# Sinkhorn and LSTM in one kernel: where the low weights are formed, one program for two, and TensorE's order in a step

**Trace summary.** One profiled execution on the slowest core, in us unless ns is written; L12 is line 12 of the kernel. 1 busy time (PEld: TensorE's weight loads), 2 busy tenths in 40 slices (PEclk: granted clock), 3 DMA queues, 4 the chain that ended last, 5 costly groups with the idle time before them and its releaser, 6 DMA issues.

```text
span 1609.2 us, 33486 instructions
## 1 busy us (share of the span) xinstructions
PE 1456.9 (91%) x11845; PEld 1017.5 (63%) x11845; DVE 1045.9 (65%) x2530; ACT 635.2 (39%) x1721; POOL 251.1 (16%) x376
## 2 busy tenths in 40 slices
PE   3699999999499999989999999999999999888886
PEld 3544444444267766767888888887777777655554
DVE  7766666666477777776555555556777777655555
ACT  7701110111245444444333333334555555444443
POOL 0011111111202222241101010101111111111111
PEclk9799999999699999999999999999999999999999
DMA  5011111111878887877777777777899996665663
GB/s 222 21 41 52 52 41 50 52 52 39 320 295 305 302 302 290 305 293 275 274 274 278 272 279 269 280 273 257 319 309 300 308 303 229 205 210 205 218 210 126
DMA packets 103089, 350.41 MB, mean 218 GB/s; under 512 B 11534, under 2 KB 13590, under 8 KB 77456
## 3 DMA queue, kind: packets, MB, share of 16 engines
q1 hardware_dynamic: 103056, 350.02, 61.0%
HBM read 191.91 MB, written 157.29 MB: 217 GB/s over the span
## 4 chain that ended last, share of the span: by engine, by line
PE 55%; DVE 9%; DMA 5%; issue 3%; ACT 1%; SPq 1%; DVEq 0%; ACTq 0%
PE z L1453 26%; PE z L1441 7%; PE z L1442 7%; PE z L1449 7%; DMA e_step<-e_scratch 4%; PE z L1436 3%; DVE gates L1170 2%; PE p_b L1430 2%; DVE gates L1168 2%; PE p_s L1430 2%; DVE ht L1187 1%; DVE z_old L1152 1%; DVE h L1180 1%; ACT gates L1025 1%; DVE z_old L1145 1%
## 5 line engine op out<-in xcount | busy, mean ns | idle before, releaser
L1453 PE MATMUL z<-weights,ht 128*128 128x512 f32 x1904 | 496.2, 404 | 36.7 <-DVE ht L1187 31.0
L1453 PEld LDWEIGHTS z<-weights,ht 128*128 128x128 f32 x1904 | 344.4, 189 | 133.2 <-DVE ht L1187 43.8
L1025 ACT ACTIVATE gates<-z_old 128x384 f32<-128x384 f32 x304 | 157.0, 517 | 304.8 <-DVE z_old L1152 245.9
L1152 DVE TENSOR_TENSOR z_old<-z,z_old 128x512 f32<-128x512 f32 x176 | 112.4, 684 | 176.5 <-PE z L1453 176.5
L1441 PE MATMUL z<-lows,xt 128*128 128x512 f32 x512 | 205.7, 402 | 0.1
L1442 PE MATMUL z<-weights,xt 128*128 128x512 f32 x512 | 200.5, 392 | 0.0
L535 PE MATMUL z<-k_part,u_parts 128*3 128x512 bf16 x2976 | 169.5, 379 | 1.4 <-ACT turned L334 1.4
L547 PE MATMUL z<-turned,v_parts 128*3 128x512 bf16 x2976 | 169.2, 379 | 0.0
L1030 ACT ACTIVATE gates<-cell 128x256 f32<-128x256 f32 x240 | 99.8, 416 | 118.1 <-DVE cell L1175 118.0
L955 POOL TENSOR_TENSOR g_new<-g_old,ht 128x512 f32<-128x512 f32 x54 | 70.2, 1300 | 482.1 <-PE z L1453 482.1
L1436 PE MATMUL z<-weights,xt 128*128 128x512 f32 x496 | 119.8, 394 | 11.6 <-DVE z_old L1145 11.6
(11 more groups left out here) (150 smaller groups left out, 1827.6 us busy)
## 6 DMA issues: line engine op xcount, KB each, us to landing
z_old<-z_scratch SPq DMA_DIRECT2D x88, 1024.0 KB, 4.9
z_scratch<-z_old SPq DMA_DIRECT2D x64, 1024.0 KB, 4.7
z_scratch<-w_raw SPq DMA_DIRECT2D x24, 1024.0 KB, 10.8
g_old<-g_scratch SPq DMA_DIRECT2D x88, 256.0 KB, 3.1
xt_scratch<-xt SPq DMA_DIRECT2D x32, 512.0 KB, 4.9
g_scratch<-g_new SPq DMA_DIRECT2D x56, 256.0 KB, 2.2
turned<-in_x_dram SPq DMA_DIRECT2D x8, 1024.0 KB, 12.1
e_step<-in_x_dram SPq DMA_DIRECT2D x32, 256.0 KB, 2.8
```

What stands on the lines that cost most here:

```text
L1025: nc.scalar.activation(gates[:, b, 0:3, :], opened[:, 0:3, :], ACT.Sigmoid)
L1152: dve.tensor_tensor(z_old[:, j, b, :, :], bank(b), z_old[:, j, b, :, :], ALU.add).then_inc(ph.pre_ready, 1)
L1453: last = pe.matmul(z[:, b, :], ht[:, j, k, :], columns(wh_hi, k, b), start=(starts and k == 0), stop=(k == HB - 1))
```

**Starting point.**

| what | before |
|---|---|
| median of 3 runs | 1607.51 us (1606.31 to 1611.25) |
| the profiled execution's own time | 1611.0 us |
| span of its profile | 1609.2 us |
| busy: TensorE, its weight loads, VectorE, ScalarE, GpSimd | 91%, 63%, 65%, 39%, 16% |
| granted TensorE clock, mean | 0.978 |
| DMA | 350.41 MB, mean 218 GB/s |
| chain that ended last | PE 55%, DVE 9%, DMA 5%, issue 3% |

**Task.**

```python
def _sinkhorn(M, r, c):                      # M = x (2, 2048, 512), r (2, 2048), c (2, 512)
    K = jnp.exp(-M / MU)                     # MU = 0.1
    K = K / jnp.maximum(K.sum(axis=(-2, -1), keepdims=True), EPS)
    r_, c_ = r[..., None], c[..., None]
    def step(carry, _):
        u, u_prev, v = carry
        diff = jnp.sqrt(jnp.sum((u - u_prev) ** 2, axis=-1))
        active = jnp.max(diff) > TOL         # 1e-9
        v_new = c_ / jnp.maximum(jnp.einsum('bnm,bnk->bmk', K, u), EPS)
        u_new = r_ / jnp.maximum(jnp.einsum('bnm,bmk->bnk', K, v_new), EPS)
        ...
    (u, _, v), _ = jax.lax.scan(step, (r_, jnp.ones_like(r_), jnp.zeros_like(c_)), None, length=31)
    return u * K * jnp.swapaxes(v, -2, -1)

def _lstm(x, h0, Wx, Wh, b):                 # 512 inputs, 512 states, Wx and Wh (512, 2048)
    xz = jnp.einsum('ntd,dk->ntk', x, Wx) + b
    def step(carry, xz_t):
        prev_h, prev_c = carry
        ai, af, ao, ag = jnp.split(xz_t + prev_h @ Wh, 4, axis=1)
        next_c = sigmoid(af) * prev_c + sigmoid(ai) * tanh(ag)
        next_h = sigmoid(ao) * tanh(next_c)
        return (next_h, next_c), next_h
    _, hs = jax.lax.scan(step, (h0, jnp.zeros_like(h0)), jnp.swapaxes(xz, 0, 1))
    return jnp.swapaxes(hs, 0, 1)

x = x + _sinkhorn(x, fside_BxS_0, cond_1024)
x = x + _lstm(x, cond_1024, Wx, Wh, b)
```

**Change tried.** There is one program with one block in place of two. The raw weights are loaded once, on ScalarE's queue: Wx after the last product with K's first half, then two steps of x and the bias (one transfer in place of four), then Wh. The raw weights stay where they are loaded, and GpSimd forms the low weights from them, 16 pieces in the first pass and 16 in the second; the second load of the weights is gone. In the first and third pass TensorE turns the first half of h ahead of the last bank of the work for the next step, and `recur_all` takes the banks in another order. VectorE forms the second half of h ahead of `form_p`; its early `form_p` calls, its `decide` in the iterations and its adds in the repeated steps change places. The semaphores of the iterations are cleared in the second pass. In the diff the indentation is that of each engine's own code.

```diff
 # SyncE
-    for b in range(B):
-        sp.wait_ge(w_done[b], ITERS + 1)
-    for j in range(2):
-        sp.dma_start(x_step[:, j, :], x_v[:, j, :]).then_inc(x_in[j], 16)
-    for k in range(KC + HB):
-        w = wx_v[k] if k < KC else wh_v[k - KC]
-        sp.dma_start(w_raw[:, k, :], w).then_inc(w_in[k], 16)
-    for done in solved_with:          # end of the first block; second block below
-        sp.sem_clear(done)
...
-    for g in range(4):
-        sp.dma_start(bias_row[:, :, g, :], bias[g * H:(g + 1) * H].rearrange("(b j) -> b j", b=HB)
-                     .partition_broadcast(P)).then_inc(bias_in, 16)
     def keep_x1(s):
...
-        if s % 4 == 3:
-            k = s // 4
-            w = wx_v[k] if k < KC else wh_v[k - KC]
-            sp.dma_start(low_raw[:, 4 * k:4 * k + 4, :].rearrange("p g m -> p (g m)"), w) \
-                .then_inc(piece_in[k % 2], 16)
...
         sp.wait_ge(second.g_summed, s + 1)
+        if s == 0:
+            for done in solved_with:
+                sp.sem_clear(done)
 # GpSimd
-    with pool.Fori(0, (KC + HB) // 2 - 1) as i:
-        for n in range(2):
-            pool.wait_ge(piece_in[n], 16 * i + 16)
-            for m in range(4):
-                form_x1(8 * i + 4 * n + m + 8, 4 * i + 2 * n + m // 2 + 4, m % 2,
-                        4 * (8 * i + 4 * n + m + 8) - 11)
-                form_lo(2 * i + n, m)
...
+    with pool.Fori(2, 2 + KC) as i:
+        four_x1(i, -11, 8)            # form_x1 four times, each with one form_lo
+    with pool.Fori(2 + KC, L // 4) as i:
+        four_x1(i, -11)
...
+    def sum_and_low(s, i, j):         # second pass
+        sum_g(second, s, i, j, None)
+        form_lo(s - 2 + 4 * KC)
+    steps(pool, 2, 2 + 4 * HB, sum_and_low)
 # ScalarE
+    def load_w(k):
+        w = wx_v[k] if k < KC else wh_v[k - KC]
+        nc.scalar.dma_start(w_raw[:, k, :], w).then_inc(chunk_in[k], 16)
+    act.wait_ge(w_done[0], ITERS + 1)
+    for k in range(KC):
+        load_w(k)
+    act.wait_ge(w_done[1], ITERS + 1)
+    for j in range(2):
+        nc.scalar.dma_start(x_step[:, j, :], x_v[:, j, :]).then_inc(x_in[j], 16)
+    nc.scalar.dma_start(bias_row[:], bias.partition_broadcast(P)).then_inc(bias_in, 16)
+    for k in range(KC, KC + HB):
+        load_w(k)
 # VectorE
     def iteration(it, par):
         add_parts(w_sums, 0, 0, it, w_done, w_turned, w_summed)
-        decide(it, par)
         form_v(it, 0)
+        decide(it, par)
...
-    for k in range(1, KC + HB, 2):
+    for k in range(1, KC, 2):
         round_w(k)
-        if k == 3:
-            form_p(2, 1, 0)
-            form_p(3, 1, 1)
     split_x(0, 0)
...
     def first_cells(s, i, j, more, before):
...
         update_cell(first, s, 1)
+        form_h(first, s, 1)
         if more:
             form_p(s + 4, i + 2, j)
-        form_h(first, s, 1)
...
-    first_cells(0, 0, 0, True, c_start)
+    first_cells(0, 0, 0, False, c_start)
+    form_p(2, 1, 0)
+    round_w(KC + 1)
+    form_p(3, 1, 1)
+    round_w(KC + 3)
+    form_p(4, 2, 0)
...
     def again_step(s, i, j, last=False, before=cell):
         add_old(again, s, i, j, 2, 2)
-        scale_cell(again, s, 0, before)
         add_old(again, s, i, j, 3, 2)
+        scale_cell(again, s, 0, before)
 # TensorE
     def iteration(it, par):
         form_w(it, par, 0, {})
-        form_w(it, par, 1, {6: lambda: add_dif(it), 7: lambda: add_w(it, 0)})
+        form_w(it, par, 1, {7: lambda: add_w(it, 0), 10: lambda: add_dif(it)})
...
     def recur_all(ph, s, j, turn_first, by_pe=HB, free=None, turn_after=0):
-        def first_half(b):
-            if b >= by_pe:
+        def half(q, b):
+            if q == 0 and b >= by_pe:
                 free(b)
-            recur(ph, j, 0, b, starts=b >= by_pe)
+            recur(ph, j, q, b, starts=q == 0 and b >= by_pe)
         pe.wait_ge(ph.ht_ready, ht_count(s, 0))
-        for b in range(HB - 1):
-            first_half(b)
+        for b in range(2):
+            half(0, b)
             if b == turn_after:
                 turn_first()
         pe.wait_ge(ph.ht_ready, ht_count(s, 1))
-        recur(ph, j, 1, 0)
-        recur(ph, j, 1, 1)
-        first_half(HB - 1)
-        recur(ph, j, 1, 2)
-        recur(ph, j, 1, 3)
+        half(1, 0)
+        half(1, 1)
+        for b in range(2, HB):
+            half(0, b)
+            half(1, b)
...
     def first_ahead(s, j, xt=True):
         pe.wait_ge(first.xt_hi_ready, s + 2)
         for b in range(HB):
+            if b == HB - 1:
+                turn_h(first, 0, first.h_ready, 2 * s + 1)
             project_hi(s + 1, 1 - j, b)
-        turn_h(first, 0, first.h_ready, 2 * s + 1)
         if xt:
             turn_x(s + 2, j)
...
     def third_ahead(s, j, free, count, h_from, h_count):
         pe.wait_ge(third.g_rounded, s + 1)
         for b in range(HB):
+            if b == HB - 1:
+                turn_h(third, 0, h_from, h_count + 1)
             add_lo(j, b, free, count + b + 1)
-        turn_h(third, 0, h_from, h_count + 1)
```

More of the change, by code:

```diff
@@ L103, in sinkhorn_lstm @@
         with ExitStack() as mem:
[L104 to L113, removed]
+            sb("k_part_home", [P, B * S * PARTS * M // 2 - (KC + HB) * G4 - 4 * M - G4], F32, mem)
             turned = sb("turned", [P, NC, LC * PARTS * KC * P], BF16, mem)
@@ L159, in sinkhorn_lstm @@
             ring = [bank[:, :].bitcast(BF16) for bank in (p_a, p_b, p_s, p_v)]
-            small = (p_a, p_b)
-            w_cols = [bank[:, 0:KC] for bank in small]
+            small_banks = (p_a, p_b)
+            w_cols = [bank[:, 0:KC] for bank in small_banks]
             dif_all = p_s[:, 0:B]
@@ L165, in sinkhorn_lstm, with solved, each @@
             row_u = p_s[:, 64:64 + L]
[L167 to L183, removed]
+        with ExitStack() as early:
+            solved_with = []
+            def solved(name):
+                solved_with.append(sem(name, early))
+                return solved_with[-1]
+            def each(name, count=B):
+                return [solved(f"{name}{n}") for n in range(count)]
+            small_in = solved("small_in")
+            zeroed = solved("zeroed")
+            ident_ready = solved("ident_ready")
+            exp_ready = solved("exp_ready")
+            first_ready = solved("first_ready")
+            rest_ready = solved("rest_ready")
+            second_ready = solved("second_ready")
+            third_ready = solved("third_ready")
+            bank_turned = solved("bank_turned")
+            kept_by_act = solved("kept_by_act")
+            kept_by_dve = solved("kept_by_dve")
+            summed = solved("summed")
+            totalled = solved("totalled")
+            scaled = solved("scaled")
+            c_turned_ready = solved("c_turned_ready")
+            prepared = solved("prepared")
             w_done = each("w_done")
@@ new lines, in next_e, with keep_xt, load_xt @@
+                        def next_e(s):
+                            j = s % 2
+                            sp.wait_ge(x1_ready, s - 1)
+                            sp.dma_start(e_step[:, j, :], e_dram[s]).then_inc(e_in[j], 16)
+                        def keep_xt(s):
+                            sp.wait_ge(first.xt_lo_ready, s + 1)
+                            sp.dma_start(xt_dram[s], xt[:, s % 2, :, :, :].rearrange("p i k j -> p (i k j)").bitcast(F32)).then_inc(first.xt_out[s % 2], 16)
+                        def load_xt(s, j):
+                            for i, part in enumerate((x_step, e_step)):
+                                sp.dma_start(part[:, j, :], xt_dram[s][:, i * M:(i + 1) * M]).then_inc(second.xt_in[j], 16)
@@ new lines, in _ @@
+                        keep_x1(0)
+                        next_e(2)
+                        next_x(2)
+                        keep_x1(1)
+                        next_e(3)
+                        for s in range(L):
+                            if s + 3 < L:
+                                next_x(s + 3)
+                            if s + 2 < L:
+                                keep_x1(s + 2)
+                            if s + 4 < L:
+                                next_e(s + 4)
+                            if s == 0:
+                                keep_xt(0)
+                            if s + 1 < L:
+                                keep_xt(s + 1)
+                            first_stores(s)
+                            if s >= L - 2:
+                                j = s % 2
+                                sp.wait_ge(first.xt_out[j], 8 * L)
+                                sp.wait_ge(first.x1_out[j], 8 * L)
+                                sp.wait_ge(first.x_turned, s + 1)
+                                load_xt(j, j)
+                                sp.wait_ge(first.g_out[j], 16)
+                                load_g(second, g_dram, j, j)
+                                if s == L - 1:
+                                    shift_cell(second, first, L)
+                                sp.wait_ge(first.gates_ready, 4 * s + 4)
```

(146 more changed lines are left out.)

2175 lines of the change are left out of this document (1016 added, 1159 removed).

**Effect.** Faster: a run takes 1.5% less time than it did.

The changed kernel takes 1583.21 us (median of 4 runs, 1582.08 to 1585.01) against 1607.2 us of before in the same session: a ratio of 0.9847, 95% interval 0.9827 to 0.9867. The forecast was 1588 us, range 1572 to 1602.

What follows compares the result with a forecast made beforehand. The prediction took the transfer-bound passage into the first LSTM pass, and that pass's steps alternating between the h recurrence and a late transfer, as bounds: -11 - 30 + 21 = -20 us, so 1588 us, range 1572 to 1602.

Steps and rivals of the forecast that it cites:

- The passage: From the Sinkhorn iterations to the first LSTM pass: earlier weight loads, one bias transfer and one program gain 11 us.
- the iterations stay as they are: Sinkhorn iterations ahead of the first pass: claimed unchanged by the change.
- The second loads: First pass: removing the 1 MB weight load every fourth step, behind which e lands late, gains 30 us.
- TensorE's new order in the first pass: First pass: turning h ahead of the last bank lengthens each step by 0.7 us, 21 us lost.
- The reason: First pass: TensorE waits for h, the last bank delays the next step, and no work follows the second turn.
- TensorE's new order in the third pass: Third pass: loses some 5 us in the same way as the first pass.
- The repeated steps: Repeated steps behind the third pass: VectorE's new order gains as much as the third pass loses, some 5 us.

**Why the sum came out, and which of its steps missed.**

The change takes 24 us off (1607.2 to 1583.2), where 20 were forecast. **The main cause is a pair of large effects in the first pass that partly cancel, beside a shorter passage into it.** Without TensorE's new order the first pass takes 264.9 us instead of 293.6, 28.7 less, most of it (24.2) from the second loads of the weights that are gone; TensorE's new order gives 20.9 of this back; and the passage from the iterations to the first pass is 10.8 us shorter. By the spans, the passage gives 10.8 us, the first pass 7.8, the repeated steps 5.9, the third pass 2.0 and the second 0.5, together 27.0 of the profiled span.

1. *The passage, forecast 11 us, from earlier loads, one bias transfer, one program and a later place of two loads of e.* Measured 10.8 us. The step missed in its parts: it held that the iterations stay as they are, and they ended some 3 us earlier (one took 10.67 us instead of 10.75); the wait of 5.25 us at the block's end is gone, and so are the 8.77 us in which SyncE's queue issued the bias ahead of its first store of x; the first bias adds came 18.4 us earlier. Of that much was given back: GpSimd waited 13.95 us for the late multiplication of e for step 2, and behind such waits TensorE's mean granted clock was 0.59 for 10 us, mostly the lower of its two levels (1.2 and 2.4 GHz), so that twelve matmuls took 4.98 us that take 3.01 in a later step. The passage was read from the two traces and not tested by a run, and it is known to about 1 us: the same instructions ended 1.2 us earlier in another run.

2. *The second loads, forecast 30 us, the whole excess of the first pass over 8.76 us a step.* The kernel before without them took 1585.0 us, its first pass 269.4 instead of 293.6 us: 24.2 us. The term was oversized because all excess was put down to one wait, that for e behind a load. Near the end of the pass GpSimd formed its last five low pieces in a row, and VectorE's products took 1.4 to 1.5 us instead of 0.42, which made a step of 13.0 us. The change forms one piece in a step and so has no such step. With the loads gone, this changed and VectorE's order new, but TensorE's order as before, the pass takes 264.9 us, 28.7 less: the sum of the term was nearly right, its one cause was not. How the last 4.5 us divide between the spread pieces and VectorE's order was not measured.

   What a load costs also depends on who stands behind the late transfer. Behind a load, e lands 8.7 us after its issue, in the kernel before and in the changed kernel with the loads put back. With its multiplication ahead of h in VectorE's program, the loads cost 24.2 us in the pass; with h moved ahead of it in the kernel before, 14.8 us (284.2 less the same 269.4, which was measured with e ahead); put back into the changed kernel, where the steps are longer besides, 10.2 us. So "removed loads" and "new order" cannot be credited apart by one number.

3. *TensorE's new order in the first pass, forecast 0.7 us a step, 21 us lost.* With the order put back the kernel took 1559.1 us, the pass 264.9 instead of 285.8 us: 20.9 us, as forecast. The reason held for most of it. In the kernel before h was ready at 640.77 us and the projections ended at 641.17, so TensorE, turning ahead of the last bank, waits 0.51 us for h, and the last bank's 1.17 us then stand between the turn and the recurrence; without work behind the second turn it waits 0.70 us for the result instead of 0.43; and the last bank ends later, so the fourth add waits 0.21 us. The parts do not add: against 8.76 us the turn alone makes 9.05, the bank order alone 9.24, both 9.36; that each hides waits of the other is an inference from these lengths. One part was not forecast: where GpSimd forms a low piece, VectorE's first product of the step takes 0.73 us instead of 0.42, and the step 9.67 us instead of 9.36. With the new banks alone that product takes 0.42 to 0.56 us, and the step 9.24 either way. So the 0.7 us a step that came out are 0.6 in the steps without low weights and 0.9 in those with them, and that their mean met the forecast is in part luck.

4. *TensorE's new order in the third pass, forecast to lose 5 us as in the first.* This step failed: the pass became 2.0 us shorter, 8.51 us a step instead of 8.59. The bank order did cost 0.2 to 0.3 us (8.33 with the old banks and the new turn, 8.90 with the new banks and the old turn). But there the turn gains 0.26 to 0.39 us. The timelines show how. The turn starts 0.06 us behind the end of h, where it stood behind the last bank and started 0.46 us behind it (1198.95 less 1198.89, 1210.60 less 1210.14). TensorE begins to load the recurrence's weights 1.12 us behind the end of h (1200.01 less 1198.89), where it was 1.36 (1211.50 less 1210.14). The third pass turns no x between the last bank and the recurrence, so the last bank's products with the low weights fill the time in which VectorE takes the turned half, and the recurrence no longer waits 0.76 us for it. In the first pass the turn of x already filled most of that time. The forecast carried the loss over without checking what stood in that gap.

5. *The repeated steps, forecast a gain of 5 us from VectorE's order.* Measured 5.9 us. VectorE's order alone brings 8.66 to 8.24 us a step; TensorE's bank order beside it takes 0.18 us back, to 8.42.

The forecast thus had most of the mechanism and the size of the large loss, and the sum of the passage. It was wrong on the iterations and on the loads as the sole cause, where other terms made up for it by luck, and on the sign in the third pass: its 7 us (5 lost in the forecast, 2.0 gained) are nearly all of what separates the forecast sum of 20 us from the 27 us between the spans.

The third pass of the changed kernel's timeline, 1190 to 1209 us, shows the gap of point 4 filled:

```profile
1198.47 0.42 DVE L1097 TENSOR_TENSOR h<-gates 128x256 f32<-128x256 f32 x1
...
1198.95 0.44 PE L1435 MATMUL p_b<-ident,h 128*128 128x128 f32 x2 [0.20 <-DVE h L1097]
...
1199.14 1.18 PE L1454 MATMUL z<-lows,xt 128*128 128x512 f32 x4
...
1200.01 0.34 PEld L1458 LDWEIGHTS z<-weights,ht 128*128 128x128 f32 x2
...
1200.15 0.63 PE L1458 MATMUL z<-weights,ht 128*128 128x512 f32 x2
```

And the same place before, 1200 to 1222 us:

```profile
1209.72 0.42 DVE L1180 TENSOR_TENSOR h<-gates 128x256 f32<-128x256 f32 x1
...
1210.60 0.38 PE L1430 MATMUL p_b<-ident,h 128*128 128x128 f32 x2
...
1211.50 0.30 PEld L1453 LDWEIGHTS z<-weights,ht 128*128 128x128 f32 x2 [0.76 <-DVE ht L1187]
```

**What to carry to other kernels.**

Put a turn ahead of other work only where the result of the turn would otherwise be waited for: count what already stands between the turn and its use, and whether the input is ready when the turn would start; the same edit cost 0.1 to 0.9 us a step in one pass, by the other order beside it, and gained 0.26 to 0.39 us in another. What a late transfer costs depends on what stands behind its consumer in that engine's program (24.2 us of a pass here with the critical instruction behind it, 14.8 with it ahead), so look at that order before and after pricing a removed transfer. When a faster and a slower part arrive in one change, undo the slower one alone: here that was worth 24 us more.

**What the runs showed of the hardware.**

VectorE's products of two SBUF operands, 0.42 us alone, took 1.25 to 1.51 us each while GpSimd ran subtractions of 1.2 to 1.4 us without a pause. VectorE's adds of a PSUM bank and an SBUF operand, 0.69 us for a single one, took no longer where GpSimd's adds of x ran beside them (four in 2.67 us, in the kernel before at 644.57 us). The Trainium skill, "SBUF — State Buffer", section "SBUF: two separate sides", states that a pair of ports is shared by VectorE and GpSimd as an exclusive lock held for a whole instruction, for VectorE's operations with two SBUF inputs among others. These runs agree, with 1.25 to 1.51 us for an instruction that has to wait for one of GpSimd's.

While the weights were loaded from ScalarE's queue, a store of x of 256 KB from SyncE's queue took 7.18 us on the chain of waits, against a median of 3.3 us over its 32 issues. The Trainium skill, "DMA: Bandwidth & Descriptors", section "Issuing engines are not separate DMA queues", states that transfers issued by different engines run on the same 16 DMA engines and interleave. The 7.18 us agree: in the kernel before, with the weights loaded from SyncE's own queue, the same store took 7.73 us, so the other queue hardly shortened it. No run here moved the loads to another queue alone.
